# Second routing of a 32-batch transformer kernel in groups of two batches instead of four, with a ring of four rows and eight lanes of x and context

## The chip, the cores and the metric

The kernel runs on one core of a Trainium2 chip. The metric is the device time of one execution in microseconds (us); three runs of the kernel before gave 2601.17 to 2603.23 us, median 2602.38 us.

## What is computed

The input is 32 batches of 112 tokens with 256 features, float32, and a context of 375 tokens per batch. Four cross attentions to the context (layers 0 to 3) alternate with four feed-forward parts. The third feed-forward part is a causal self attention with 16 heads and a mixture of eight experts with two experts per token; the fourth has eight experts, one per token, with a capacity. The reference, cut to what the change touches:

```python
x = x + tanh(g_xattn[0]) * L0_xattn(layernorm(x), ctx, ctx, mask)
x = x + tanh(g_ffn[0]) * L0_ffn(layernorm(x), w_gate, w_up, w_down)      # silu(gate) * up
x = x + tanh(g_xattn[1]) * L1_xattn(layernorm(x), ctx, ctx, Wq, bq, Wk, bk, Wv, bv, Wo, bo)
x = x + tanh(g_ffn[1]) * L1_ffn(layernorm(x), ...)                       # two quantised linears
x = x + tanh(g_xattn[2]) * L2_xattn(ctx, layernorm(x), ctx, W, b)
x = x + tanh(g_ffn[2]) * L2_ffn(layernorm(x), ...)      # self attention, then _moe
x = x + tanh(g_xattn[3]) * L3_xattn(layernorm(x), ctx, ctx, mask, ...)
x = x + tanh(g_ffn[3]) * L3_ffn(layernorm(x), Wr, W1, W2)

def _moe(x, w_gate, b_gate, ...):                       # K = 2 of E = 8 experts
    logits = xf @ w_gate + b_gate
    probs = softmax(logits)
    top_p, top_i = top_k(probs, K)
    for e in range(E):
        mask = active.any(axis=0)
        cumsum = jnp.cumsum(mask) - 1                   # place of a token in its expert's list
        ...
        out = out.at[indices].add(eo * rp)
```

## The kernel before

The program has five stages, one after the other: loading and folding of weights; a first phase with everything up to the logits of the second routing; the experts of layer 2; a fourth phase (third cross attention and third routing); the experts of layer 3 with the last gather. Between two stages all engines meet, and semaphores are cleared.

The change lies in the first phase. There each batch goes through seven sections: `a0` (cross attention 0), `f0` (feed-forward 0), `c1` (cross attention 1), `f1` (feed-forward 1), `c2` (cross attention 2), `s2` (scores of the self attention, four rounds of four heads), `m2` (its weights times values, projection, norm, logits). Each section has its own PSUM bank (`ps_a0` to `ps_s2`; `m2` has two, `ps_m2` and `ps_m2b`), so of each section one batch at a time is at work, and many batches at once are under way in different sections. A section is written per engine as a generator; each `yield` ends a **turn**. `FIRST_ORDER` is a table written out by hand (by a planner, offline) that gives for each engine the order in which turns of all batches stand in its queue: `c1.7*2` means two turns of section c1 of batch 7. Engines run their queues strictly in that order and wait at semaphores.

A batch keeps its activations `x` and its context `ctx` in a **lane**: `L['x'][:, h.lane, :]` and `L['ctx'][:, h.lane, ...]` with `h.lane = batch % DEPTH`, DEPTH = 7. The load of x of batch b waits until batch b - 7 has written `m2_base`, near its end (`a0_sync`); the load of its context, issued by ScalarE, waits until `c2` of batch b - 7 has used it.

After each fourth batch a section `r2` routes four batches together (`TOGETHER` = 4). On VectorE it is 30 small instructions (`R2_STEPS`), each of which waits for the one before it (`done`); ScalarE adds one exponential, TensorE the ranks (`ranks_of`: one matmul with the triangle, TOGETHER - 1 matmuls for the batches ahead, one for the count so far) into bank `ps_m2b`, and GpSimd then scatters the normed rows, two indirect DMAs per batch. While the ranks lie in `ps_m2b`, the next batch's `m2` can't write it: `m2_tensor` has

```python
if h.batch and h.batch % TOGETHER == 0:
    pe.wait_ge(h.sem('r2_step'), R2_STEPS * (h.batch // TOGETHER - 1) + R2_PLACED)
```

R2_PLACED is the 24th of the 30 steps. The rows to scatter stand in a ring `m2_y` of `Y_DEPTH` = 8 rows of 259 floats; a batch's row is written once the scatters of the group with batch b - 8 have landed.

Of the kernel before, what the change touches and what calls it, by code (L numbers as in the profile page):

```python
# [134 lines left out]
DEPTH = 7  # L135
# [4 lines left out]
Y_DEPTH = 8  # L140
# [45 lines left out]
def wait_past(queue, h, name, back):  # L186

    if h.batch >= back:
        queue.wait_ge(*h.past(name, back))
# [145 lines left out]
def a0_sync(sync, h, a, k, W, L, scratch):  # L335
    b = h.batch
    yield
    wait_past(sync, h, 'm2_base', DEPTH)
    sync.dma_start(L['x'][:, h.lane, :], a['x'][b]).then_inc(h.sem(f'x_in{h.lane}'), 16)
    wait_past(sync, h, 'mask16', 2)  # L340
    sync.dma_start(own(L, h, 'mask_i'), a['mask_Bx1xS2_ik0'][b].broadcast_to([3, S_CTX])
                   ).then_inc(h.sem(f'mask_in{h.par}'), 16)
# [62 lines left out]
def a0_vector(v, h, a, k, W, L, scratch):  # L405
    x = L['x'][:, h.lane, :]
    yield
    v.wait_ge(*h.landed('x_in'))
# [581 lines left out]
TOGETHER = 4  # L990
# [64 lines left out]
def r2_vector(v, h, a, k, W, L, scratch):  # L1055
# [56 lines left out]
    for c, slot in enumerate((slot0, slot1)):  # L1112
# [33 lines left out]
    'tensor':  # L1146
# [1551 lines left out]
```

## Time and profile before

| | |
|---|---|
| median of 3 runs | 2602.38 us (2601.17 to 2603.23) |
| profiled execution: its own time | 2606.46 us |
| span of its trace | 2604.7 us |
| loading of weights, until about | 47 us |
| first phase, about | 47 to 1429 us |
| first to last issue of expert weights of layer 2, the core otherwise nearly idle | 1428.85 to 1488 us |
| experts of layer 2 | 1493 to about 1960 us |
| fourth phase, experts of layer 3, gather | to the end |

PE is TensorE, PEld its weight loads, DVE VectorE, ACT ScalarE, POOL GpSimd, SP the engine that issues most DMAs (SPq, ACTq and POOLq are issues from these engines' queues). Tile names leave numbers out: `one_ps_c` is the bank of c1 or of c2, `one_r_...` are the tiles of r2, `one_m_y` the ring m2_y, `all_logits` is logits2. The first phase is read in three parts: a **fill** from the first norm to the logits of batch 0 (about 50 to 246 us), a **middle** until batch 31 starts (1204 us), and a **drain** until the logits of batch 31 (1401 us), behind which the last routing follows.

### The profile page before, as it was taken

To read this page: it belongs to the slowest core of one execution; us is meant where nothing else is said; L and a number is where in the kernel's file an instruction comes from. 1 tells how busy PE (TensorE), PEld (TensorE's weight loads), DVE (VectorE), ACT (ScalarE), POOL (GpSimd) and SP (SyncE) were. 2 spreads that over 40 slices of the span, in tenths; PEclk is the share of its full clock that TensorE was granted. 3 is DMA by queue.
4 is the path that set the end of the run, shared out by engine and by line. 5 is a ranking of instruction groups with operands and counts; after the bars stand their busy time and mean duration, and the time that the engine had idled before them with its cause. 6 is when DMAs were issued, how large, how long until landed. Compare 5 with 4: busy or idle time off the path is not lost. (4 is left out here: it accounts for less than half of the span.)

```text
span 2604.7 us, 42278 instructions
## 1 busy us (share of the span) xinstructions
PE 2230.3 (86%) x14997; PEld 1874.3 (72%) x14997; DVE 1485.8 (57%) x3948; ACT 989.6 (38%) x2549; POOL 566.8 (22%) x986
## 2 busy tenths in 40 slices
PE   2889999999989999999973099999993999699992
PEld 2677777777878777777752099999993877577781
DVE  3368788888888888888853044444442455411102
ACT  0245465555455455645531033333331544211110
POOL 0122323242423433324221100000001343300004
PEclk9999999999999999999975599999996999899996
DMA  5000001010100101001001900000004222243314
GB/s 172 24 8 26 27 17 50 24 42 28 35 28 26 40 28 44 22 22 34 20 23 35 349 15 20 20 19 20 19 9 135 85 92 81 65 134 101 100 34 122
DMA packets 127950, 142.96 MB, mean 55 GB/s; under 512 B 22160, under 2 KB 117808, under 8 KB 127616
## 3 DMA queue, kind: packets, MB, share of 16 engines
q1 hardware_dynamic: 103520, 109.37, 13.6%
q0 software_dynamic: 6528, 15.84, 2.0%
q10 hardware_dynamic: 17696, 15.05, 1.9%
q8 instruction: 124, 2.03, 0.3%
q14 instruction: 82, 0.67, 0.1%
HBM read 100.40 MB, written 39.81 MB: 54 GB/s over the span
## 5 line engine op out<-in xcount | busy, mean ns | idle before, releaser
L1885 ACT ACTIVATE experts_moe_hiddenT<-experts_moe_h_ps,experts_moe_bias 128x128 f32<-128x128 f32 x504 | 143.7, 368 | 305.9 <-PE experts_moe_h_ps L1843 301.2
L1843 PEld LDWEIGHTS experts_moe_h_ps<-experts_moe_xT,experts_moe_w_now 128*128 128x128 f32 x2016 | 237.7, 194 | 7.4 <-DVE experts_moe_xT L1897 4.2
L1843 PE MATMUL experts_moe_h_ps<-experts_moe_xT,experts_moe_w_now 128*128 128x128 f32 x2016 | 238.3, 277 | 3.6 <-DVE experts_moe_xT L1897 3.6
L1855 PE MATMUL experts_moe_o_ps<-weights_w_out,experts_moe_hiddenT 128*128 x1008 | 227.8, 379 | 0.0
L1855 PEld LDWEIGHTS experts_moe_o_ps<-weights_w_out,experts_moe_hiddenT 128*128 128x128 f32 x1008 | 186.7, 190 | 22.8
L2550 PE MATMUL experts_o_ps<-experts_w,experts_hT 128*112 128x256 f32 x640 | 139.5, 379 | 0.0
L2568 ACT ACTIVATE experts_hT<-experts_h_ps 128x224 f32<-128x224 f32 (+1 forms) x128 | 51.7, 404 | 227.3 <-PE experts_h_ps L2538 227.3
L2550 PEld LDWEIGHTS experts_o_ps<-experts_w,experts_hT 128*112 128x112 f32 x640 | 112.7, 177 | 24.3
L2538 PE MATMUL experts_h_ps<-experts_xT,experts_w 128*128 128x224 f32 (+1 forms) x512 | 124.1, 404 | 0.0
L798 PE MATMUL one_ps_s<-one_s_keys,one_s_qT 128*112 128x448 f32 x256 | 122.8, 561 | 0.0
L2538 PEld LDWEIGHTS experts_h_ps<-experts_xT,experts_w 128*128 128x128 f32 x512 | 98.1, 192 | 25.2 <-issue 1.5
L2452 POOL IOTA four_iota_e<- 112x8 int32 x1 | 0.1, 129 | 530.9 <-POOLq L78 530.9
L435 PE MATMUL one_ps_f<-one_f_hT,one_w_gateT 128*128 128x112 f32 x768 | 104.2, 279 | 7.9 <-DVE one_f_hid L475 6.7
L1897 DVE TENSOR_SCALAR experts_moe_xT<-experts_moe_x_ps,weights_gain,weights_shift 128x128 f32<-128x128 f32 x126 | 46.0, 407 | 109.7 <-PE experts_moe_x_ps L1830 109.7
L435 PEld LDWEIGHTS one_ps_f<-one_f_hT,one_w_gateT 128*128 128x128 f32 x768 | 96.3, 193 | 16.9 <-DVE one_f_hid L475 9.7
L435 PE MATMUL one_ps_f<-one_f_hT,one_w_upT 128*128 128x112 f32 x768 | 102.2, 276 | 0.0
L824 ACT ACTIVATE one_s_wide<-one_s_wide 112x448 f32<-112x448 f32 x128 | 73.5, 576 | 67.4 <-DVE one_s_wide L872 66.8
L2618 POOL DMA_INDIRECT gather_last_y<-scratch_moe_y,keep_index x32 | 29.9, 933 | 300.8 <-PEq L2600 291.3
L2590 DVE COPY experts_y<-experts_o_ps 112x256 f32<-112x256 f32 x40 | 17.0, 425 | 136.5 <-PE experts_o_ps L2550 136.5
L435 PEld LDWEIGHTS one_ps_f<-one_f_hT,one_w_upT 128*128 128x128 f32 x768 | 94.3, 193 | 0.0
L287 PE MATMUL one_ps_c<-one_ctxT,one_c_qT 128*112 128x375 f32 x256 | 92.6, 483 | 1.5 <-ACT one_c_qT L315 1.2
L309 ACT ACTIVATE one_m_eT<-one_ps_m 112x448 f32<-112x448 f32 x128 | 69.4, 542 | 63.2 <-PE one_ps_m L898 62.3
(427 smaller groups left out, 5365.4 us busy)
## 6 DMA issues: line engine op xcount, KB each, us to landing
experts_w<-in_L_ffn_W_dram SPq DMA_DIRECT2D x16, 1024.0 KB, 6.2
one_ctx<-in_ctx_dram ACTq DMA_DIRECT2D x32, 375.0 KB
four_ctx<-in_ctx_dram SPq DMA_DIRECT2D x32, 375.0 KB
weights_w_fc<-in_L_ffn_w_fc_dram SPq DMA_DIRECT2D x8, 1024.0 KB, 13.9
weights_w_out<-in_L_ffn_w_fcproj_dram SPq DMA_DIRECT2D x8, 1024.0 KB, 12.5
experts_moe_rows<-scratch_moe_x SPq DMA_DIRECT2D x63, 129.5 KB, 2.1
scratch_moe_x<-all_zeros SPq DMA_DIRECT2D x32, 140.0 KB
experts_rows<-scratch_moe_x SPq DMA_DIRECT2D x8, 560.0 KB, 8.8
```

The lines of the kernel that those rows point to most:

```text
L287: mm = pe.matmul(ps[0:T, 0:S_CTX], q[:, c * T:(c + 1) * T], ctxT[:, c, :], start=(c == 0), stop=(c == KD - 1 and stop))
L309: s.activation(dst, src, ACT.Copy, scale=scale).then_inc(h.sem(done), 1)
L435: mm = pe.matmul(out, w[:, c, o:o + P], own(L, h, 'f0_hT')[:, c * T:(c + 1) * T], start=(c == 0), stop=(c == KD - 1))
L798: pe.matmul(ps[0:T, 0:4 * T], L['s2_qT'][:, r % 2, c * T:(c + 1) * T], L['s2_keys'][:, c, :], start=False, stop=True).then_inc(h.sem('s2_s ...
L824: s.activation(w, w, ACT.Exp).then_inc(h.sem('s2_probs'), 1)
L1843: mm = pe.matmul(h_ps[use % 4][:, f % 4 * P:(f % 4 + 1) * P], w_now[:, j % 2, c, f * P:(f + 1) * P], xT[:, j % 2, c * P:(c + 1) * P], star ...
L1855: mm = pe.matmul(o_ps[j % 2][:, 0:D], hT[:, j % 2, f * P:(f + 1) * P], w_out[:, bass.ds(e, 1), f, :].rearrange("p o n -> p (o n)"), start= ...
L1885: s.activation(hT[:, j % 2, f * P:(f + 1) * P], h_ps[use % 4][:, f % 4 * P:(f % 4 + 1) * P], ACT.Gelu_apprx_tanh, bias=bias[:, j % 2, f:f ...
L1897: last = v.tensor_scalar(xT[:, j % 2, c * P:(c + 1) * P], x_ps[j % 2][:, c * P:(c + 1) * P], X['gain'][:, c:c + 1], X['shift'][:, c:c + 1] ...
L2538: mm = pe.matmul(h_ps[use % 4][:, 0:(t1 - t0) * T], w1[e % 2][:, c, f * P:(f + 1) * P], xT[:, e % 2, c, t0 * T:t1 * T], start=(c == 0), st ...
L2550: mm = pe.matmul(o_ps[use % 2][0:T, 0:D], hT[:, e % 2, f, t * T:(t + 1) * T], w2[e % 2][:, f, :], start=(f == 0), stop=(f == KF - 1))
L2568: s.activation(hT[:, e % 2, f, t0 * T:t1 * T], h_ps[use % 4][:, 0:(t1 - t0) * T], ACT.Relu).then_inc(m.sem('h_copied'), 1)
```

## The change

TOGETHER goes from 4 to 2, so r2 runs 16 times, on two batches each, and the ranks take one matmul for the batch ahead instead of three. Y_DEPTH goes from 8 to 4. DEPTH goes from 7 to 8. The semaphores of the x loads stay few: they go by `batch % 4`, and for that the load of x of batch b also waits until `a0` of batch b - 4 has read its x. All five tables of FIRST_ORDER are written anew.

```diff
-DEPTH = 7
+DEPTH = 8
-Y_DEPTH = 8
+Y_DEPTH = 4
@@ a0_sync
     wait_past(sync, h, 'm2_base', DEPTH)
-    sync.dma_start(L['x'][:, h.lane, :], a['x'][b]).then_inc(h.sem(f'x_in{h.lane}'), 16)
+    wait_past(sync, h, 'a0_normed', 4)
+    sync.dma_start(L['x'][:, h.lane, :], a['x'][b]).then_inc(h.sem(f'x_in{b % 4}'), 16)
@@ a0_vector
-    v.wait_ge(*h.landed('x_in'))
+    v.wait_ge(h.sem(f'x_in{h.batch % 4}'), 16 * (h.batch // 4 + 1))
-TOGETHER = 4
+TOGETHER = 2
@@ FIRST_ORDER, 'sync' (its beginning; the tables of all five engines change)
-        'a0.0 a0.1 a0.2 a0.3 a0.4 a0.5 a0.6 c1.0*2 c1.1*2 c1.2*2 c1.3*2 a0.7 m2.0 c1.4*2 m2.1 a0.8 c1.5*2 '
+        'a0.0 a0.1 a0.2 a0.3 a0.4 a0.5 a0.6 a0.7 c1.0*2 c1.1*2 c1.2*2 c1.3*2 m2.0 a0.8 c1.4*2 m2.1 a0.9 '
```

Counted in the tables of TensorE: of its 1480 turns before, 166 stand up to the last turn of m2 of batch 0, 1113 between that and the first turn of a0 of batch 31, and 201 from there on. Now there are 1488 turns, and these numbers are 176, 1080 and 232. On VectorE the 1592 turns become 1680, all 88 more of them r2's; 22 turns of r2 stood behind the first turn of a0.31 there, and 54 do now. In the same middle stretch on TensorE, two turns that follow each other within one section of one batch have at most one other turn between them in 167 of 939 cases before (17.8%), and in 141 of 909 now (15.5%).

ScalarE's queue at the start of the first phase, before: the context loads of the first lanes stand ahead of the first copy of a turned context (`one_ctxT`).

```order
L379 DMA one_ctx<-in_ctx_dram 125x3x256 x7
L309 ACTIVATE one_ctxT<-one_ps_a 128x375 x2
L309 ACTIVATE one_a_hT<-one_ps_a 128x224
L390 ACTIVATE one_a_e<-one_ps_a,one_a_small 112x375
L309 ACTIVATE one_a_eT<-one_ps_a 125x336
```

And now:

```order
L380 DMA one_ctx<-in_ctx_dram 125x3x256 x8
L309 ACTIVATE one_ctxT<-one_ps_a 128x375 x2
L309 ACTIVATE one_a_hT<-one_ps_a 128x224
L391 ACTIVATE one_a_e<-one_ps_a,one_a_small 112x375
L309 ACTIVATE one_a_eT<-one_ps_a 125x336
```

One load more stands ahead of the first copy; in the tables the context of batch 0 was the first of the seven and is the second of the eight.

VectorE's queue near the end of the first phase, before: from the logits of batch 29 (L986, bank `one_ps_m2b`) on, with rounds of s2 of batch 30 (L868, L872) and the end of c2 of batch 31 (L328 to L332).

```order
L986 TENSOR_TENSOR all_logits<-one_ps_m2b,one_route_bias 112x8
L868 TENSOR_REDUCE one_s_small<-one_ps_s 112x4
L872 TENSOR_TENSOR one_s_wide<-one_ps_s,one_s_small 112x448
L328 RECIPROCAL one_c_small<-one_ps_c 112x1
L330 TENSOR_SCALAR one_c_small<-one_c_small,all_gate 112x1
L332 SCALAR_TENSOR_TENSOR one_x<-one_ps_c,one_c_small,one_x 112x256
L868 TENSOR_REDUCE one_s_small<-one_ps_s 112x4
L872 TENSOR_TENSOR one_s_wide<-one_ps_s,one_s_small 112x448
```

The same place now, from the logits of batch 29 on: eleven rows of the routing of batches 28 and 29, then the first round of s2 of batch 31.

```order
L987 TENSOR_TENSOR all_logits<-one_ps_m2b,one_route_bias 112x8
L1080 TENSOR_REDUCE one_r_small<-all_logits 112x2
L1081 TENSOR_TENSOR all_logits<-all_logits,one_r_small 112x16
L1085 TENSOR_REDUCE one_r_small<-all_logits 112x2
L1086 RECIPROCAL one_r_small<-one_r_small 112x2
L1087 TENSOR_TENSOR all_logits<-all_logits,one_r_small 112x16
L1090 TENSOR_REDUCE one_r_small<-all_logits 112x2
L1091 TENSOR_TENSOR one_r_eq<-all_logits,one_r_small 112x16
L1092 TENSOR_TENSOR one_r_eq<-one_r_eq,one_rank 112x16
L1094 TENSOR_REDUCE one_r_small<-one_r_eq 112x2
L1095 TENSOR_TENSOR one_r_oh<-one_r_eq,one_r_small 112x16
L1097 SCALAR_TENSOR_TENSOR all_logits<-one_r_oh,all_logits 112x16
```

All 30 rows of this routing stand between the rounds of s2 of batch 31, in blocks of 11, 6, 7 and 6; before, no routing stood there. The rows read 16 elements where they read 32.

TensorE's queue where the ranks of the first group stand (L1001 to L1006), before batch 4's m2 writes the same bank (L910):

```order
L1001 MATMUL one_ps_m2b<-one_r_taken,all_tri 112x32
L1004 MATMUL one_ps_m2b<-one_r_taken,all_ones 112x24
L1004 MATMUL one_ps_m2b<-one_r_taken,all_ones 112x16
L1004 MATMUL one_ps_m2b<-one_r_taken,all_ones 112x8
L1006 MATMUL one_ps_m2b<-all_counted,all_ones 112x32
L295 MATMUL one_ps_a<-all_ident,one_a_e 125x112 x3
L779 MATMUL one_ps_s<-one_s_hT,one_w_qkv 128x112 x8
L441 MATMUL one_ps_f<-one_w_downT,one_f_hid 112x256 x6
L302 MATMUL one_ps_a<-one_ctx,one_a_eT 112x257 x3
L910 MATMUL one_ps_m2b<-one_m_eT,one_s_v 32x112 x16
```

Now, before batch 2's m2 writes it:

```order
L1002 MATMUL one_ps_m2b<-one_r_taken,all_tri 112x16
L1005 MATMUL one_ps_m2b<-one_r_taken,all_ones 112x8
L1007 MATMUL one_ps_m2b<-all_counted,all_ones 112x16
L613 MATMUL one_ps_f<-one_w1q,one_f_qT 112x512 x2
L899 MATMUL one_ps_m<-all_ident,one_s_wide 112x112 x4
L442 MATMUL one_ps_f<-one_w_downT,one_f_hid 112x256 x6
L911 MATMUL one_ps_m2b<-one_m_eT,one_s_v 32x112 x16
```

Three rank rows stand where five did, and this happens ahead of every even batch, not of every fourth.

## Rows read from the trace of the kernel before

**Rows 1.** The page: busy time and share of each engine.
```profile
PE 2230.3 (86%) x14997; PEld 1874.3 (72%) x14997; DVE 1485.8 (57%) x3948; ACT 989.6 (38%) x2549; POOL 566.8 (22%) x986
```

**Rows 2.** Windows: length, busy us and instructions of each engine, PE clock, DMA.
```profile
50.00:246.00 196.00, 161.32 (x1066) 132.45 (x1067) 113.23 (x293) 70.28 (x173) 42.53 (x87) 0.98 0.09 26
246.00:1204.00 958.00, 909.96 (x6688) 739.52 (x6687) 806.09 (x2087) 519.80 (x1189) 321.24 (x557) 0.99 0.11 32
1204.00:1402.00 198.00, 165.50 (x1088) 122.55 (x1087) 133.61 (x331) 86.66 (x195) 48.51 (x84) 0.84 0.06 18
```

**Rows 3.** Timeline of SP's queue, start and length in us, two places.
```profile
273.92 0.30 SPq L881 DMA_DIRECT2D scratch_base<-one_m_base  x1
...
275.40 0.53 SPq L339 DMA_DIRECT2D one_x<-in_x_dram  x1
...
1200.48 0.30 SPq L881 DMA_DIRECT2D scratch_base<-one_m_base  x1
...
1201.74 0.54 SPq L339 DMA_DIRECT2D one_x<-in_x_dram  x1
```

**Rows 4.** Tiles a0_stats, logits: ns min/median/max, first and last start.
```profile
L244 DVE BATCH_NORM_STATS2 one_a_stats<-one_x x32: 414/418/429, 50.8 to 1204.3; 112x6 f32<-112x256 f32 x32
L986 DVE TENSOR_TENSOR all_logits<-one_ps_m2b,one_route_bias x32: 132/156/167, 246.0 to 1401.2; 112x8 f32<-112x8 f32 x32
```

**Rows 5.** Timeline, start of the first phase, ScalarE and TensorE; then a window.
```profile
47.11 18.48 ACTq L379 DMA_DIRECT2D one_ctx<-in_ctx_dram  x7
65.64 0.48 ACT L309 ACTIVATE one_ctxT<-one_ps_a 128x375 f32<-128x375 f32 x1 [61.58 <-issue]
...
66.18 0.89 PE L355 MATMUL one_ps_a<-all_ident,one_ctx 125*128 125x125 f32 x3 [11.93 <-ACT one_ctxT L309]
...
48.00:66.00 18.00, 0.89 (x3) 0.50 (x3) 1.02 (x3) 0.36 (x1) 1.78 (x4) 1.00 0.42 132
```

**Rows 6.** Timeline, the last routing: its first and last steps, ranks, scatters.
```profile
1401.36 0.19 DVE L1079 TENSOR_REDUCE one_r_small<-all_logits 112x4 f32<-112x32 f32 x1
...
1405.51 0.58 PE L1001 MATMUL one_ps_m2b<-one_r_taken,all_tri 112*112 112x32 f32 x2 [4.38 <-DVE one_r_taken L1097]
1405.90 1.27 PE L1004 MATMUL one_ps_m2b<-one_r_taken,all_ones 112*112 112x24 f32 x6
1407.02 0.56 PE L1006 MATMUL one_ps_m2b<-all_counted,all_ones 112*112 112x32 f32 x2
1407.69 0.19 DVE L1109 TENSOR_TENSOR one_r_tmp<-one_ps_m2b,one_base 112x32 f32<-112x32 f32 x1 [0.85 <-PE one_ps_m2b L1006]
1409.01 0.17 DVE L1116 CAST one_r_index<-one_r_small 112x4 uint32<-112x4 f32 x1
1409.47 1.05 POOL L1049 DMA_INDIRECT scratch_moe_x<-one_m_y,one_r_index  x1 [10.92 <-DVE one_r_index L1116]
1418.29 0.94 POOL L1049 DMA_INDIRECT scratch_moe_x<-one_m_y,one_r_index  x1 [0.31 <-issue]
1428.85 0.41 SPq L1784 DMA_DIRECT2D weights_w_fc<-in_L_ffn_w_fc_dram  x1
```

**Rows 7.** The same operation on 32 and (third routing) mostly 64 elements.
```profile
L1090 DVE TENSOR_TENSOR one_r_eq<-all_logits,one_r_small x16: 191/191/211, 389.2 to 1404.4; 112x32 f32<-112x32 f32 x16
L2233 DVE TENSOR_TENSOR four_r_eq<-all_logits,four_r_small x5: 191/224/225, 2086.6 to 2258.5; 112x64 f32<-112x64 f32 x3, 112x32 f32<-112x32 f32 x2
```

**Rows 8.** Timeline around the group end of batch 7, VectorE and TensorE.
```profile
524.03 0.16 DVE L986 TENSOR_TENSOR all_logits<-one_ps_m2b,one_route_bias 112x8 f32<-112x8 f32 x1
...
546.04 0.36 PE L1006 MATMUL one_ps_m2b<-all_counted,all_ones 112*112 112x32 f32 x2
552.41 0.78 PE L910 MATMUL one_ps_m2b<-one_m_eT,one_s_v 112*32 112x112 f32 x24
```

**Rows 9.** Timeline, logits of batch 29, then m2's output of batch 30.
```profile
1355.14 0.17 DVE L986 TENSOR_TENSOR all_logits<-one_ps_m2b,one_route_bias 112x8 f32<-112x8 f32 x1
...
1364.73 0.49 PE L910 MATMUL one_ps_m2b<-one_m_eT,one_s_v 112*32 112x112 f32 x12 [0.63 <-ACT one_m_eT L309]
```

540 rows, old and new, of the table FIRST_ORDER are left out of this document.

## The prediction

> **What bounds the kernel now.** I began with the page's busy line [rows 1]: TensorE is busy 86% of the span, VectorE 57%, over stages that differ, so it only says that the answer lies inside a stage. The change touches the first phase alone, and I cut that one in windows [rows 2]. In the middle, 958 us long, TensorE is busy 909.96 us (95%) and VectorE 806.09 us (84%); both have little room, 48.0 and 151.9 us. In the fill TensorE idles 196 - 161.3 = 34.7 us, in the drain 198 - 165.5 = 32.5 us, and there its mean clock is 0.84.
>
> The next question is what holds the middle at its pace. SP's timeline [rows 3] shows that x of a new batch is loaded 1.5 us (273.92 to 275.40) and 1.3 us (1200.48 to 1201.74) behind the store of m2_base of the batch seven back: a batch starts when a lane comes free, and no earlier. So seven lanes are a limit everywhere, and TensorE's 5% idle is what seven lanes leave. The first norm of the phase begins at 50.8 us, that of batch 31 at 1204.3; the logits of batch 0 come at 246.0, those of batch 31 at 1401.2 [rows 4]. A batch that runs through nearly alone thus takes about 196 us, at either end.
>
> **The change part by part.** All sums are in turns of TensorE's queue, as the part on the change counts them, and are made against the profiled execution (2606.5 us; 4.1 us above the median of the runs).
>
> *Middle.* 958 us for 1113 turns is 0.861 us a turn [rows 2]. Now 1080 turns stand there, since the eighth lane moves 10 turns into the fill and 31 into the drain. At the old pace that is 929.6 us: **-28.4**. These turns aren't gone; what they cost where they now stand follows.
>
> *Fill.* Ten turns more, at the old pace 8.6 us; hidden they cost 0. TensorE's idle time there is 34.7 us, but 11.9 of it is one wait of the second transpose for ScalarE [rows 5], before which nothing new can go. I take **+3**, nearer to hidden.
>
> *Eighth context.* ScalarE issues seven context loads in 18.48 us, because the issues are held back by the transfers, and its first copy follows at 65.64 [rows 5]. TensorE waits for just this copy. An eighth load ahead of it costs 18.48/7 = 2.6 us by the issues, and 384 KB at the window's 132 GB/s is 2.9 us by the transfers: **+3**. Bounds: 2.6 to 3.6, the latter if each paced issue counts (18.48 over the five that don't go out at once). That batch 0's context is now second costs nothing, as the copy comes later than its landing anyway. The new wait of the x loads for a0_normed of the batch four back costs nothing either: the mask load behind each x load already waits for a conversion two batches back, which itself waits for a0's scores of the batch four back, and those come later than the norm.
>
> *Drain.* 31 turns more, at the old pace 26.7 us, hidden 0. TensorE idles 32.5 us there. I take a quarter, **+7**. Batch 31's last rounds now share VectorE with a routing of 30 steps (next paragraph, 6.2 us) in blocks of up to 11. Bounds 0 and 6.2; the rounds wait for TensorE in between, so half: **+3**.
>
> *More routing on VectorE.* The steps of the last routing stand 0.22 us apart (1407.69 to 1409.01 is six of them [rows 6]), so a group is 30 x 0.22 = 6.6 us. Half the elements save little: the same operation takes 224 ns on 64 elements and 191 on 32 [rows 7], 33 ns for 32 elements, so about 17 ns for 16; on the 22 steps that read whole tables that is 0.4 us, and a group of two costs 6.2. Sixteen at 6.2 less eight at 6.6 is 46.4 us more on VectorE, 28.6 of it in the middle (11 groups for 6). The Trainium skill speaks against the change here: Perfetto Trace Analysis, Optimizing Scalar/DVE Operations, puts a fixed access time of some 60 ns on each VectorE instruction from SBUF and advises grouping if the engine is saturated. The trace agrees that size hardly matters, 191 against 224 ns.
> What the 28.6 us cost: 0 if VectorE's 151.9 us idle take them, 28.6 if all delay TensorE. In return, an eighth batch spreads the turns: tight neighbours fall from 17.8% to 15.5%, by 13%, and 13% of TensorE's 48.0 us idle is 6.2. For the routing I take the same size, a fifth of 28.6, since TensorE waits only 5% of the time for anybody: together **0**.
>
> *Ring of four rows.* A row of m2_y is now reused four batches on, after a group whose last logits lie three batches back, some 3 x 37 us (958 us for about 26 batches). Index and scatter need about 18 us at the end of the phase, where they are eight (1401.36 to 1419.23 [rows 6]). Nothing. TensorE's ranks: 16 x 3 rows for 8 x 5, each of two instructions, 16 more of 0.2 us spread over the phase; in the turns already.
>
> *End of the phase.* This part lies on the path with nothing beside it: the next stage's first load goes out at 1428.85, behind the last of eight scatters that start 1409.47 to 1418.29, 1.26 apart [rows 6]. Four fewer: -5.0. VectorE waits 0.85 us for ranks of five rows; with three, two of them 0.42 us each less, -0.8. Smaller steps, -0.4. Sum **-6.2**.
>
> Sum: -28.4 + 3 + 3 + 7 + 3 + 0 - 6.2 = -18.6; 2606.5 - 18.6 = 2587.9 profiled, and 2602.4 - 18.6 = **2584** as a median.
>
> **The rivals.**
> *The lane pays in full.* TensorE's busy time overlaps between pipelined matmuls, and its weight loads are busy only 739.5 of 958 us [rows 2], so more than 48 us may be stalls. If half of the 48 goes and fill and drain hide all turns, the sum loses 24 + 3 + 7: 2550. For it: everything starts at a free lane [rows 3]. Against: VectorE gets fuller. The Trainium skill (Trainium Kernel Development and Optimization, Best Practices) says to judge distance from the roofline by the weight loads' busy share, not the matmuls'; by it the middle would stand at 77%, not 95%. Whether it means time to be gained, no row shows.
> *VectorE becomes the bound* (the other side). If its in-order queue can't be fuller than the 84.1% it has now [rows 2], its middle work of 806.1 x 1080/1113 + 28.6 = 810.8 us needs 964 us instead of 929.6: 34 us more, 2618. It decides from a VectorE share of about 87.2% (810.8/929.6), which the forecast needs. For it: 30 chained steps in front of everybody's copies and norms. Against: VectorE still has 119 us idle.
> *m2 waits for the routing.* The ranks hold m2's bank. At the group end of batch 7 batch 8's output starts 28.4 us after the logits (524.03 to 552.41 [rows 8]); where no group ends, 9.6 us (1355.14 to 1364.73 [rows 9]). Eight more group ends at 18.8 us each hold a lane longer; over eight lanes that is 8 x 18.8/8 = 19 us: 2603. Against: 18.8 is a place where the order leaves room; bare, the 24 steps up to R2_PLACED take 1407.88 - 1401.36 = 6.5 us, less than 9.6. With the forecast's other terms but nothing hidden in the drain, the same time comes out (+20).
> *The order's odd places.* Loads of x now stand between a store and the read back of c1, as a0.11 within c1.7; if SP waits there for m2_base, c1 stalls. Before, the table had such places too. Within the forecast's own range.
>
> **How the numbers follow.** Forecast 0.42 (own range 2573 to 2597); lane in full 0.20; m2's wait or an unhidden drain 0.18; VectorE the bound 0.15; something else 0.05. The range cuts the outer half of the two outer cases: 2552 to 2612. A measurement here tells 0.2% (5.2 us) from no change: faster is below 2597.2. The forecast but for its edge, the full lane and a part of the rest make 0.64; same 0.18, mostly m2's wait; slower 0.18.
>
> **What would show it.** In the new profile: ScalarE's first copy about 3 us later (68 to 69 us); TensorE's time between the logits of batch 0 and the first norm of batch 31 about 930 us, with VectorE at 87% there; batch 31 from first norm to logits 205 to 210 us; from its logits to the next stage's first load 21.5 us instead of 27.7; x still loaded right behind a m2_base, now of the batch eight back. Wrong: VectorE no fuller than 84% and the middle above 950 us (VectorE bound); waits of `one_ps_m2b` for the routing's tile (m2's wait); a middle under 905 us (lane in full).

## The result and the profile after

The changed kernel takes 2641.89 us (median of 4 runs, 2640.83 to 2645.75) against 2602.81 us for the kernel before on the same chip: ratio 1.0136, 95% interval 1.0111 to 1.0161, so 39 us **slower**. The forecast was 2584 us, faster than before; its range ended at 2612.

The page's line of busy times, answering to [rows 1], shows 240 more instructions and 32.3 us more on VectorE, and TensorE nearly as before:

```profile
PE 2245.4 (85%) x15013; PEld 1886.1 (71%) x15013; DVE 1518.1 (57%) x4188; ACT 982.8 (37%) x2549; POOL 568.2 (22%) x986
```

First norm of batch 0 and of batch 31, first and last logits (the tiles of [rows 4]):

```profile
L244 DVE BATCH_NORM_STATS2 one_a_stats<-one_x x32: 393/418/428, 49.6 to 1192.2; 112x6 f32<-112x256 f32 x32
L987 DVE TENSOR_TENSOR all_logits<-one_ps_m2b,one_route_bias x32: 133/156/168, 261.4 to 1435.1; 112x8 f32<-112x8 f32 x32
```

These four times cut the first phase into a fill (to the first logits), a middle (to the last batch's first norm) and a drain (to the last logits). The windows at these cuts, answering to [rows 2]: length, then busy us and instructions of PE, PEld, DVE, ACT and POOL, then PE clock, DMA share and GB/s:

```profile
49.60:261.40 211.80, 175.97 (x1139) 143.88 (x1139) 122.20 (x311) 76.23 (x182) 48.45 (x94) 0.90 0.09 27
261.40:1192.20 930.80, 883.89 (x6495) 719.53 (x6496) 793.01 (x2173) 493.03 (x1156) 306.24 (x537) 0.99 0.11 31
1192.20:1435.10 242.90, 191.63 (x1225) 143.15 (x1223) 169.53 (x464) 100.31 (x219) 62.78 (x101) 0.83 0.07 19
```

The sum over the span, from these and the rows of before: start of the phase -1.2 us (50.8 to 49.6), fill +16.6 (195.2 to 211.8), middle -27.5 (958.3 to 930.8), drain +46.0 (196.9 to 242.9), end of the phase -6.4 (27.65 to 21.25), later stages +8.1; together 35.6, which is 2640.3 - 2604.7. A lane still sets a batch's start: x is loaded 1.3 us behind the store of the batch eight back, as in [rows 3]:

```profile
289.39 0.30 SPq L882 DMA_DIRECT2D scratch_base<-one_m_base  x1
...
290.71 0.47 SPq L340 DMA_DIRECT2D one_x<-in_x_dram  x1
```

The start of ScalarE (eight context loads and the first copy) and the last routing with its ranks and scatters answer to [rows 5] and [rows 6]:

```profile
45.64 22.03 ACTq L380 DMA_DIRECT2D one_ctx<-in_ctx_dram  x8
67.72 0.48 ACT L309 ACTIVATE one_ctxT<-one_ps_a 128x375 f32<-128x375 f32 x1 [63.66 <-issue]
...
1440.54 0.17 DVE L1110 TENSOR_TENSOR one_r_tmp<-one_ps_m2b,one_base 112x16 f32<-112x16 f32 x1
...
1441.79 0.17 DVE L1117 CAST one_r_index<-one_r_small 112x2 uint32<-112x2 f32 x1
...
1446.09 0.94 POOL L1050 DMA_INDIRECT scratch_moe_x<-one_m_y,one_r_index  x1 [0.30 <-issue]
...
1456.35 0.41 SPq L1787 DMA_DIRECT2D weights_w_fc<-in_L_ffn_w_fc_dram  x1
```

The first copy is 2.1 us later, the first logits 15.4. The steps of the chain stand 0.21 us apart (1440.54 to 1441.79 is six of them), each 0.17 us long, for half of the elements of [rows 6]. Among TensorE's waits over the three parts, one line is for the routing in the bank of the outputs (columns: total us, times, longest):

```profile
PE one_ps_m2b L911 <- DVE one_r_tmp L1110: 2.5, 2, 2.1
```

From this alone the loss seems to lie in the drain, and the middle to be just what was forecast. The experiments show that neither is so.

### The profile page after: what moved, and what is told of

Read it like the earlier page. It is cut to its first block and busy times, and to the rows that moved or that the text cites. A ratio compares the mean times of both kernels' runs of the same rounds, so it can differ in the third digit from the quotient of the medians.

```text
span 2640.3 us, 42653 instructions
## 1 busy us (share of the span) xinstructions
PE 2245.4 (85%) x15013; PEld 1886.1 (71%) x15013; DVE 1518.1 (57%) x4188; ACT 982.8 (37%) x2549; POOL 568.2 (22%) x986
## 5 line engine op out<-in xcount | busy, mean ns | idle before, releaser
L825 ACT ACTIVATE one_s_wide<-one_s_wide 112x448 f32<-112x448 f32 x128 | 73.4, 576 | 71.7 <-DVE one_s_wide L873 71.0
```

What stands on the lines that cost most here:

```text
L825: s.activation(w, w, ACT.Exp).then_inc(h.sem('s2_probs'), 1)
```

## Experiments

Each is compared with runs of the kernel before on its own chip. The table gives, from the profiled execution, fill, middle and drain, their sum (first norm to last logits) and the median with its ratio to before. In e3 and e4 the later stages have fewer rows to work on, so only the first phase is read.

How finely this can be read: the median of before on these chips was 2611.6 us for e1 to e4, 2609.4 for e5 to e8, 2604.8 for e9 to e12, 2606.9 for e13 to e16 and 2605.2 for e17 and e18, so runs of different groups are compared by their ratios. Fill, middle, drain and sum come from one execution each; 20 runs of before on one chip lay between 2597.6 and 2618.7 us, so a difference of two sums says little below some 10 us.

| | fill | middle | drain | sum | median | ratio (95%) |
|---|---|---|---|---|---|---|
| before | 195.2 | 958.3 | 196.9 | 1350.4 | 2602.8 | |
| changed | 211.8 | 930.8 | 242.9 | 1385.5 | 2641.9 | 1.0136 (1.0111-1.0161) |
| e1, 7 lanes, groups of 2 | 198.3 | 1002.9 | 199.9 | 1401.1 | 2658.9 | 1.0193 (1.0167-1.0218) |
| e2, e1's order, changed tiles | 200.5 | 1002.8 | 199.9 | 1403.2 | 2657.9 | 1.0175 (1.0152-1.0199) |
| e3, changed, half the routings | 213.7 | 927.5 | 237.7 | 1378.9 | | |
| e4, before, one routing | 196.9 | 949.9 | 188.7 | 1335.5 | | |
| e5, before, new order | 190.6 | 961.5 | 188.7 | 1340.8 | 2599.9 | 0.9962 (0.9941-0.9984) |
| e6, 7 lanes, groups of 2, new order | 201.4 | 996.6 | 189.6 | 1387.6 | 2644.4 | 1.0142 (1.0115-1.0169) |
| e7, changed, new order | 219.4 | 924.0 | 228.5 | 1371.9 | 2629.5 | 1.0080 (1.0053-1.0106) |
| e8, before, last batch apart, new order | 192.7 | 973.1 | 191.4 | 1357.2 | 2605.1 | 0.9986 (0.9970-1.0002) |
| e9, before + chained vector work | 197.4 | 998.6 | 204.9 | 1400.9 | 2658.2 | 1.0211 (1.0183-1.0240) |
| e10, changed, half of routing on GpSimd | 211.5 | 940.9 | 241.2 | 1393.6 | 2648.2 | 1.0166 (1.0138-1.0193) |
| e11, e10, new order | 219.1 | 916.9 | 220.4 | 1356.4 | 2611.0 | 1.0013 (0.9996-1.0031) |
| e12, before, half on GpSimd, new order | 204.2 | 952.1 | 182.8 | 1339.1 | 2596.9 | 0.9954 (0.9932-0.9975) |
| e13, before + unchained vector work | 197.2 | 980.2 | 192.6 | 1370.0 | 2629.0 | 1.0090 (1.0067-1.0113) |
| e14, before + the same on ScalarE | 200.8 | 964.7 | 190.7 | 1356.2 | 2616.5 | 1.0044 (1.0022-1.0067) |
| e15, before, exps by head, new order | 199.1 | 943.7 | 179.6 | 1322.4 | 2587.4 | 0.9935 (0.9911-0.9959) |
| e16, changed, exps by head, new order | 213.5 | 890.2 | 221.6 | 1325.3 | 2578.3 | 0.9890 (0.9867-0.9913) |
| e17, 7 lanes, groups of 2, exps by head, new order | 198.8 | 962.1 | 184.9 | 1345.8 | 2598.0 | 0.9970 (0.9956-0.9984) |
| e18, e16 and half on GpSimd, new order | 223.3 | 873.8 | 218.6 | 1315.7 | 2568.0 | 0.9857 (0.9835-0.9879) |

### e1 to e4: routing or lane

**e1**: the routing's part alone, on seven lanes. The engines' lists are those of before, with the pieces of the added routings put in.

```diff
-Y_DEPTH = 8
+Y_DEPTH = 4
-TOGETHER = 4
+TOGETHER = 2
 # FIRST_ORDER['vector'], around the logits of batch 5
-... m2.5 a0.11 f1.8 m2.5 c2.7 c1.10 f0.11 s2.6 f0.11 a0.12 ...
+... m2.5 a0.11 f1.8 m2.5 c2.7 r2.5 c1.10 f0.11 s2.6 r2.5*2 f0.11 a0.12 ...
```

> The routing half of the change alone: groups of two and the ring of four rows on seven lanes, in the order of before, with the eight added routings put in behind the logits of batches 1, 5, ... 29. Theory R (the added routing work on VectorE, 46 us in all, is what the time was lost to): phase one is 25 to 40 us longer than before, the whole 2622 to 2640 us, with VectorE's share of the middle near 88%. Theory L (the eighth lane only moves turns into the first filling and the drain, where they are not hidden): the routing is hidden, the whole is 2594 to 2606 us, and the drain (first norm of batch 31 to its logits) stays within 5 us of 197.

The sum grew by 50.7 us, 3.1 of it in the fill, 44.6 in the middle and 3.0 in the drain, more than either theory said:

```profile
49.60:247.90 198.30, 164.88 (x1066) 135.12 (x1067) 112.87 (x293) 70.37 (x173) 42.55 (x87) 0.90 0.08 25
247.90:1250.80 1002.90, 929.94 (x6703) 756.56 (x6702) 836.22 (x2268) 521.26 (x1195) 320.28 (x558) 0.97 0.10 31
1250.80:1450.70 199.90, 161.33 (x1093) 120.14 (x1092) 142.74 (x387) 86.57 (x195) 52.59 (x88) 0.88 0.07 20
```

VectorE's share of the middle is 83.4%, not theory R's 88% and no more than before's 84.1%. The routing isn't hidden at all. What lies between e1 and the changed kernel is the lane with the order that uses it: -15.6 us, made of +13.5 in the fill, -72.1 in the middle and +43.0 in the drain.

**e2**: the changed kernel's code and tiles with e1's lists.

```diff
 DEPTH = 8
-FIRST_ORDER = (the changed kernel's)
+FIRST_ORDER = (e1's)
```

> The changed kernel with all its tiles (eight lanes of x and context, groups of two, ring of four), but with the order of the run above, which has seven batches on the way. Theory R: as that run within 5 us, since lane and tiles cost nothing, and 0 to 15 us slower or faster than the changed kernel. Theory L: 30 to 40 us faster than the changed kernel, 2594 to 2606 us, since drain and filling are those of before.

As e1 within 2.1 us in the sum; slower than the changed kernel by 17.7 us in the sum and 10 by the ratios. Room for an eighth batch gives nothing by itself; the order that uses it gives the 15.6.

**e3** leaves out half of the routings of the changed kernel, **e4** seven of eight of before (the edits cut to their main lines).

```diff
 def ends_group(h):
-    return h.batch % TOGETHER == TOGETHER - 1
+    return h.batch % 4 == 3          # e3, groups of two
+    return h.batch in ENDING         # e4, ENDING from SECOND_GROUPS = ((28, 32),)
```

> The changed kernel with its own order of eight lanes, but only batches 4g+2 and 4g+3 are routed and scattered (the first two of each four are left out, so that later stages have half the rows and only phase one is to be read). It has eight routings, as before has. Theory R: phase one falls by 25 to 40 us against the changed kernel, logits of batch 31 at 1395 to 1410 us instead of 1435. Theory L: at most 8 us, logits of batch 31 at 1427 to 1435, drain still over 235 us.

> The kernel before with seven of its eight second routings left out (only batches 28 to 31 are routed, later stages have an eighth of the rows, only phase one is to be read). It takes some 40 us of work from VectorE, none from TensorE but the ranks. Theory R: VectorE's time costs nearly its own length, so the logits of batch 31 come at 1355 to 1370 us instead of 1401. Theory L: TensorE sets the pace and VectorE's time is hidden, so they come at 1393 to 1401.

In e3 6.6 us came back, with the last logits at 1430.2 us, which are theory L's numbers; in e4 14.9 came back, between the two theories (1385.5 us). Yet theory L can't be the whole, since it had the routing hidden, and e1 had cost 50.7 us for about as much work. In e3 the drain is still 237.7 us, so the routing isn't what lengthened the drain.

### e5 to e8: is it the order?

The engines' lists were sought anew for each kernel, with the same effort: turns are moved along a list as long as a reckoning with the durations of the trace of before says that the phase gets shorter. Nothing is concluded from the reckoning itself. The diff is `FIRST_ORDER` alone, for e6 on e1 and for e7 on the changed kernel. e8 also cuts the groups to 7 x 4, 3 and 1:

```diff
+SECOND_GROUPS = ((0, 4), (4, 8), (8, 12), (12, 16), (16, 20), (20, 24), (24, 28), (28, 31), (31, 32))
```

> The kernel before (seven lanes, groups of four, ring of eight), with a new order for its five engines: turns were moved one by one along each list for as long as a reckoning with the mean durations of the profile of before made the phase shorter. It is the yardstick for the next two, whose orders were sought in the same way and for as long. I expect 2510 to 2590 us; if tight orders fail on the chip's own scatter of waits, 2600 or more.

> Seven lanes, groups of two and the ring of four rows, with an order sought in the same way. Theory R (eight more routings cost nearly their length in VectorE's time whatever the order): 30 to 45 us slower than the yardstick. Theory O (the loss is the order's alone, a good order hides the routings): within 8 us of the yardstick.

> The changed kernel (eight lanes, groups of two, ring of four), with an order sought in the same way. Theory R, with a lane that is worth nothing: as the run before it within 8 us, 25 to 45 us slower than the yardstick. Theory O: within 8 us of the yardstick. If the eighth lane does pay in a good order, it is at least 15 us faster than the seven lanes with groups of two.

> Seven lanes, groups of four but for the last four batches, which are routed as three and one, so that two scatters stand at the end instead of eight and there is one routing more in all; order sought in the same way. Theory R: one routing costs up to 6 us and the shorter end gives back 9, so 0 to 8 us faster than the yardstick; if the added routing is not hidden at all in the drain, the same or up to 5 us slower.

The sought order gave before far less than expected: 9.6 us in the sum, ratio 0.9962. Groups of two cost 46.8 us in the sum (e6 - e5) and 44.5 by the medians; the eighth lane gives 15.7 (e7 - e6, 14.9 by the medians). With other lists these are the same two prices as before, so neither is a flaw of the first lists; that no order at all could hide the routings isn't shown. e8's shorter end (18.6 us instead of 27.6) is not seen in the total: its sum is 16.4 us longer than e5's and its median 5.2, for one more routing and other lists, which this run can't part.

### e9, e13, e14: what in a routing costs

**e9** is the kernel before, untouched but for 30 small instructions on VectorE, eight times, at e1's places and on tiles of their own:

```diff
 def r2_vector(v, h, a, k, W, L, scratch):
+    if h.batch % 4 == 1:
+        yield from r2_extra(v, h, a, k, W, L, scratch)    # the 30 steps of a group of two, each waiting for the last
+        return
```

> The kernel before in all (seven lanes, groups of four, ring of eight), and on VectorE alone, at the places where the first run had its added routings, the same 30 small instructions of a group of two on tiles of their own, eight times. Nothing on the other engines, no new wait between engines, no scatter moved; the outputs are the reference's. Theory R (the cost of the added routings is VectorE's time): phase one grows by 40 to 51 us, as in the first run, the whole is 2642 to 2655 us. Theory W (the cost is in what hangs on a routing: its exponential, the ranks on TensorE in the bank of the outputs, the ring of four rows): at most 15 us.

The sum grew by 50.5 us (the median by 53.4). VectorE's work alone costs what the routing cost in e1; no part of it is left for the exponential, the ranks, their bank and the ring of four that would stand out of the runs' spread.

**e13** takes the chain away and keeps number and sizes of the instructions, with simpler operations (the first line below is e9's); **e14** puts as many copies on ScalarE. The edits are cut to one instruction each.

```diff
-    done(v.tensor_tensor(eq, p, spread(pm, full), ALU.is_equal))      # waits for its own end
+    v.tensor_tensor(L['r2_extra'][:, :, ...], ones, ones, ALU.add)    # e13: one wait per piece
+    s.activation(L['r2_extra'][:, :, ...], ones, ACT.Copy)            # e14
```

> As the run with vector work alone, but the 30 small instructions of each added group read one constant tile, so that none waits for the one before it (there is one wait on the engine's own count at the head of each of the 11 pieces). It splits the 55 us of that run: if they are the instructions' busy time, this run is 40 to 55 us slower than before too; if they are the gaps of a chain in which each instruction waits for the last, 25 us or less.

> The control: the same 11 pieces of three small instructions at the same places of the order, but on ScalarE (copies of 112x16, some 0.23 us each, 55 us in all), none on VectorE. Theory R (only VectorE's time is scarce): 5 to 20 us slower than before, since ScalarE is idle for half of the phase but every chain passes through it. If any engine's list that grows by 46 us costs as much, 45 us or more.

e13: +19.6 us in the sum (22.1 by the medians), not 50.5. Two stretches of VectorE's timeline (start, length), e9 first, then e13, show why:

```profile
477.58 0.17 DVE L1108 TENSOR_TENSOR one_r_extra<-one_r_extra 112x16 f32<-112x16 f32 x1
477.78 0.17 DVE L1109 TENSOR_REDUCE one_r_extra_small<-one_r_extra 112x2 f32<-112x16 f32 x1
477.98 0.17 DVE L1110 CAST one_r_extra_index<-one_r_extra_small 112x2 uint32<-112x2 f32 x1
478.18 0.55 DVE L321 TENSOR_REDUCE one_a_small<-one_ps_a 112x1 f32<-112x375 f32 x1
```

```profile
470.98 0.17 DVE L1073 TENSOR_TENSOR one_r_extra<-one_r_extra 112x16 f32<-112x16 f32 x1
471.06 0.16 DVE L1069 TENSOR_REDUCE one_r_extra_small<-one_r_extra 112x2 f32<-112x16 f32 x1
471.14 0.16 DVE L1071 TENSOR_SCALAR one_r_extra_small<-one_r_extra_row 112x2 f32<-112x2 f32 x1
471.21 0.54 DVE L321 TENSOR_REDUCE one_a_small<-one_ps_a 112x1 f32<-112x375 f32 x1
```

Both show some 0.17 us for one instruction, but they start 0.20 us apart in e9 and 0.08 in e13, where they overlap. 240 x 0.20 = 48 us and 240 x 0.08 = 19 us: the time from start to start, not the sum of the durations shown (some 40 us in both), is what each run paid, and it paid it nearly one for one. (In the windows' busy times an overlap counts once; they grow by 40.3 us in e9 and 21.3 in e13.)

The rows of waits say that none of it went into idle time. Summed over the middle, VectorE waits 117.5 us for other engines and DMAs in before, and still 122.0 in e9, 123.2 in e13 and 126.3 in e1; TensorE's waits grow from 45.6 us to 71.7, 58.7 and 70.6.

e14 cost 5.8 us in the sum and 10 by the medians, for 26.6 us more of busy ScalarE over the three parts; that is less than the 55 us expected, so it says that ScalarE's time is cheaper, not by how much exactly.

### e10 to e12: part of the routing on GpSimd

The edit, cut to one of the sums:

```diff
-    done(v.tensor_reduce(slot, hots[c], AX.X, ALU.add))
+    done(gp.tensor_tensor(fold, hots[c][:, :, 0:4], hots[c][:, :, 4:8], ALU.add))     # and two more halvings
 # R2_STEPS of VectorE 30 -> 18; the other 12 (counts, row values, places) are 16 on GpSimd
```

> The changed kernel, with the second half of each routing (counts, three values of a row, places) moved from VectorE to GpSimd, which does the two sums over eight values by halves; VectorE keeps 18 of its 30 instructions. The order of the rest stays. Theory R in its simple form (each us of VectorE's time is worth about one): 16 x 12 instructions at 0.24 us from start to start, so 30 to 45 us faster than the changed kernel. As leaving out half the routings gave only 7 us in this same order, I rather expect 0 to 12 us: in a fixed order time that goes from VectorE leaves gaps, since the other engines' lists were laid out for it.

> The run before with an order sought as those of the third to first last runs of the second series were, so that the lists are laid out for the shorter VectorE. Theory R: 20 to 40 us faster than the changed kernel in its sought order (2629.5), so 2590 to 2610 us; if GpSimd's longer list becomes what is waited for, no gain over 2629.5.

> The kernel before (seven lanes, groups of four) with the same half on GpSimd and an order sought in the same way. Theory R: half the gain of the run before, 8 to 20 us under the yardstick's 2600, so 2580 to 2592 us, faster than both kernels; if GpSimd becomes what is waited for, 2600 or more.

In the changed kernel's own order the step gained nothing: the sum is 8.1 us longer (e10), the two ratios' intervals overlap. GpSimd now stands still in its list until VectorE has got through the first half (row of GpSimd's waits):

```profile
POOL one_r_count L1061 <- DVE one_r_taken L1132: 73.4, 13, 10.4
```

That wait isn't new: in the changed kernel GpSimd waited 67.7 us, 12 times, in front of the scatters (`scratch_moe_x`) for the end of the same routings. So what e10 lost, if it lost anything, isn't shown. With lists sought for it, the step gains 15.5 us in the sum on e7 (some 17 by the ratios). For before it gains 1.7 in the sum and 2 by the ratios (e12 to e5, intervals overlapping), not the 8 to 20 expected; half as much work is moved.

### e15 to e18: room on VectorE

The edit, shortened:

```diff
-        v.tensor_tensor(round_of(L, h, r)..., scores, by_head..., ALU.subtract)          # VectorE, 128 x 0.625 us
-        s.activation(w, w, ACT.Exp)                                                      # one of 112x448
+        for j in range(4):                                                               # ScalarE, from the bank
+            last = s.activation(round_of(L, h, r)[:, j * T:(j + 1) * T], ps[0:T, j * T:(j + 1) * T], ACT.Exp,
+                                bias=own(L, h, 's2_small')[:, 4 * r + j:4 * r + j + 1])  # minus the head's maximum
```

> The kernel before with 128 subtractions of 0.625 us (80 us) taken from VectorE: the exponential of the second attention's scores is taken by ScalarE head by head straight from the bank of the scores, with minus the head's maximum as its bias, four instructions of 112x112 in place of one of 112x448 (ScalarE gets some 80 us more). Order sought as in the second series. Theory R: VectorE's time is what phase one is made of, so 30 to 60 us faster than the yardstick, 2540 to 2570 us. If TensorE is the bound (its floor of starts is close), or the bank of the scores, which is now free only after the exponential, no gain: 2590 or more.

> The changed kernel with the same step, order sought in the same way. With 80 us less on VectorE the added routings should cost less than the 44 us that they cost in the second series, and the lane pay as before: within 15 us of the run before it, where without the step the changed kernel was 30 us behind. If the routings' price is a matter of chains and not of VectorE's room, it stays 25 to 35 us behind.

> Seven lanes with groups of two, the exponentials by head on ScalarE, order sought as for the two runs before. It splits the sign change of those two (the changed kernel 9 us faster once VectorE has room). If the added routings now cost little and the lane is worth its 15 us as before: 2585 to 2600 us, that is 0 to 12 us slower than seven lanes with groups of four (2587) and 8 to 20 us slower than the changed kernel with the step (2578). If the routings still cost their 44 us and the lane pays more than 40: 2620 or more.

> The changed kernel with both steps (exponentials by head on ScalarE, the second half of each routing on GpSimd), order sought anew: the candidate for a version that beats all others. VectorE loses 12 of the 30 instructions of each routing, 192 in all at 0.2 us from start to start, 39 us. If VectorE still set the pace, 25 us or more are gained on 2578; as TensorE is busy for 95% and more of the middle in every kernel, I expect 5 to 15 us: 2563 to 2575 us.

For 80 us less on VectorE before gains only 18.4 us in the sum (e15 to e5) and 7 by the ratios, whose intervals overlap; 30 to 60 were expected. The 18.4 is on the high side, since e15's profiled execution was its fastest, 6.3 us under its median. It isn't the price of VectorE's time alone either: ScalarE is busy 68 us longer (749.4 for 681.4), and the scores' bank is held until the exponentials are done. With this step in both kernels, groups of two cost 23.4 us in the sum instead of 46.8 (e17 - e15; by the ratios 9 instead of 47, the shorter end of the phase included in both), and the lane gives 20.5 (e16 - e17; 21 by the ratios). So the change about pays for itself: e16 is 9.1 us faster than e15 by the medians, but the two ratios' intervals overlap by a hair (0.9911 and 0.9913) and the spans are alike (2579.0 and 2579.4). The middles of e16 and of e18:

```profile
263.90:1154.10 890.20, 865.34 (x6448) 715.06 (x6448) 741.27 (x2064) 527.55 (x1425) 307.58 (x535) 0.99 0.11 33
```

```profile
273.00:1146.80 873.80, 851.99 (x6391) 702.03 (x6389) 705.06 (x1919) 532.89 (x1420) 351.00 (x705) 1.00 0.11 33
```

TensorE's idle time in the middle falls from 48.0 us [rows 2] to 24.9 and 21.8. e18, the change with both steps, is the fastest of all: 2568.0 us, 1.4% under before.

## Why the prediction was wrong

**The failed step is the price of the routing**: "What the 28.6 us cost", answered with "TensorE waits only 5% of the time for anybody: together 0". Its size was right (46.4 us more on VectorE; 240 steps at 0.20 are 48), its price wasn't 0 but 50.7 (e1), 46.8 (e6), 50.5 with nothing else changed (e9). With 46.4 in place of 0 the sum would have been 2630 us (2624 if the 6.2 us that the 0 set against it are kept) against 2641.9. Two inferences failed there. VectorE's "151.9 us idle" was taken for room. 117.5 us of it are waits for others, and these were no shorter with the added work than without it (e9, e13, e1): even e13's 19 us, in which no instruction waits for its neighbour, lengthened the phase by 19.6. And TensorE's 5% idle was taken for its sensitivity to VectorE; its waits for others grew by 13 to 26 us in these runs. How a late VectorE instruction reaches every engine in turn was not followed, so why the waits stay is open; that VectorE and TensorE are nearly balanced in before is a reading that fits e4 (14.9 us back, for 37.0 us less of busy VectorE) and e1 (50.7 us lost), not something shown. That the lists were laid out for the longer VectorE may add to it: e10 gained nothing until it was reordered (e11). The Trainium skill's rule that was cited against the change (Perfetto Trace Analysis, Optimizing Scalar/DVE Operations: group operations if the engine is saturated) was the right one to weigh; the runs agree, with 46.8 to 50.7 us for eight groups more.

**Middle.** Forecast 929.6 us, measured 930.8, and yet wrong: two errors cancel. The routing alone makes it 1002.9 (e1), the lane then takes off 72.1, not 28.4. 208 fewer matmuls (6703 to 6495) at e1's 0.1496 us each are 31.1 of it; the other 41.0 is pace, which is back at 0.1433 us a matmul, where before was (958.3/6691 = 0.1432). The forecast had kept the pace, and given the lane only the 6.2 us that it set against the routing.

**Fill and drain.** Forecast +3, +3 (the eighth context) and +7, +3; measured +16.6 and +46.0, of which the lane's are 13.5 and 43.0 (from e1). The context's share is right: the eight loads take 22.03 us of ScalarE's queue for 18.48, so the eighth cost 3.6 us, of which 2.1 show in the first copy, since the loads began 1.5 us earlier. The moved turns weren't mostly hidden: 132 matmuls more in the drain for 43.0 us are 0.33 us each, twice the middle's price. Of the 43.0, 30.3 are busy time of TensorE (161.3 to 191.6) and 12.7 idle time; its clock was 0.83 there, for 0.88 in e1 and 0.84 in before. In the sought orders it is 192 matmuls more for 38.9 us, 0.20 each, at 0.92 and 0.93 (e7 - e6), so the 0.33 belongs to these lists. The routing has little part in the drain (e1 +3.0, e9 +8.0, e3 -5.2). The terms can't be judged one by one, since the lane moves turns over both borders. Those that are the lane's, -28.4 + 3 + 3 + 7 = -15.4 (-21.6 with the 6.2 us of spread), meet the lane's measured -15.6, -15.7 and -20.5 (e16 - e17): right in the total by luck, from errors of opposite sign.

**Ring, ranks, bank.** Rightly nothing that shows: e9 costs what e1 does, without them. With that the rival "m2 waits for the routing" falls; the changed kernel has 2.5 us of such waits in all.

**End of the phase.** Forecast -6.2, measured -6.4: 21.25 us, with steps 0.21 us apart instead of 0.22, four scatters instead of eight and a shorter wait for the ranks.

**The rivals.** "VectorE becomes the bound" came nearest, with chance 0.15 and a price of 34 us in the middle; e1 shows 44.6. The sign that I had set for it, no fuller than 84% and the middle above 950 us, would have denied it: the changed kernel has 85.2% and 930.8 us, since the lane hid the middle's length. Its rule, a queue no fuller than 84.1%, gives the middles of e1, e9 and e13 within 10 us (83.4%, 83.8% and 83.9%), but fails where work is taken away (e4: 81.6%) and with the lane (85.2%), so it is no limit of the engine. "The lane pays in full" falls, though in the middle it paid more than that rival said.

**Left open.** The 8.1 us of the later stages, whose code is unchanged. From the next stage's first load to the end of the span it is 1175.9 us before and 1184.0 after. Over the other runs with all rows it is 1176.3 to 1180.7 with groups of four and 1179.0 to 1184.4 with groups of two: the ranges overlap, and whether it hangs on the change wasn't settled. Nor was it shown why a matmul more in the drain costs 0.20 to 0.33 us, or how fill and drain could hide the lane's turns.

## What to carry over

In a pipeline of in-order queues as full as these (TensorE 95%, VectorE 84%), price work added to VectorE at its full length from start to start (count of instructions times their spacing in the trace, own waits included). Work taken away gave much less back: 14.9 us for seven routings in the same order, and even with new lists 18.4 for 80 us moved to ScalarE. Idle time of such a queue is no room until it is shown that its waits for others shrink. Judge a change by the whole stage; a window whose ends move with the change can match a forecast while both of its terms are wrong. And what an exchange costs depends on the room: here the same change loses 39 us, or about breaks even once 80 us are off VectorE, so free the engine first.

## What the runs showed of the hardware

Small VectorE instructions (112x16) are shown as 0.16 to 0.17 us each, but start 0.08 us apart when none needs the last one's result (e13), so that they overlap, and 0.20 us apart when each waits for the last one's end (e9). In a routing of 30 steps that is the difference between 2.4 and 6 us. The Trainium skill (Perfetto Trace Analysis, Optimizing Scalar/DVE Operations) says that a profiled VectorE instruction shows about twice its engine-busy time, since the acknowledgement of its write overlaps with the next one; e13 agrees, 0.17 us shown and 0.08 from start to start. The Trainium skill (VectorE: DVE Perf Modes, The DRAIN you can't avoid) reports that eight tensor copies took the same time with a semaphore after each as with one after the last. That doesn't carry over to instructions as small as these: 0.20 against 0.08 us, and 50.5 against 19.6 us for 240 of them.

Halving the elements from 112x32 to 112x16 took an instruction from 191 [rows 7] to 174 ns. An exponential of 112x112 from PSUM is shown with 357 ns on ScalarE, but four in a row overlap and took 1.10 us (e16, 700.00 to 701.10 us), in place of one of 0.577 for 112x448:

```profile
L827 ACT ACTIVATE one_s_wide<-one_ps_s,one_s_small x512: 345/357/402, 208.4 to 1360.7; 112x112 f32<-112x112 f32 x171
```
